# One-hots built on ScalarE, and three smaller rearrangements, in a two-layer graph kernel

### What does this kernel compute?

```python
def _L0_gnn_ref(node_features, edge_index, edge_features, W1, b1, W2, b2, W3, b3, W4, b4):
    edge_input = jnp.concatenate([node_features[src_idx], node_features[tgt_idx], edge_features], axis=-1)
    h = jax.nn.relu(edge_input @ W1 + b1)
    messages = h @ W2 + b2
    aggregated = jax.ops.segment_sum(messages, tgt_idx, num_segments=NUM_NODES)
    g = jax.nn.relu(jnp.concatenate([node_features, aggregated], axis=-1) @ W3 + b3)
    return node_features + g @ W4 + b4

def _L1_gnn_ref(x, W, attn_src, attn_dst, edge_index, edge_type):
    h_all = jnp.einsum('nf,rof->rno', x, W).reshape(r, n, h, d)
    h_src, h_dst = h_all[edge_type, src], h_all[edge_type, dst]
    scores = jnp.einsum('ehd,hd->eh', h_src, attn_src) + jnp.einsum('ehd,hd->eh', h_dst, attn_dst)
    scores = jnp.where(scores > 0, scores, NEG_SLOPE * scores)
    amax = jnp.maximum(jax.ops.segment_max(scores, dst, num_segments=n), 0.0)
    w = jnp.exp(scores - amax[dst])
    w = w / (jax.ops.segment_sum(w, dst, num_segments=n) + 1e-12)[dst]
    return jax.ops.segment_sum(h_src * w[..., None], dst, num_segments=n).reshape(n, h * d)

x = _layernorm(x + _L0_gnn_ref(x, edge_index, edge_attr_64, ...), axis=-1)
x = _layernorm(x + _L1_gnn_ref(x, ..., edge_index, edge_type_8), axis=-1)
```

### What does the change do?

Tables stage: TensorE begins with the node tables, and the step table matmuls come after node tiles 1, 2 and 3, with the matching VectorE work; GpSimd's zeroing of the 128 x 10240 accumulator comes after the step tables. Stage 1: the buffer `pt` is given twice the room, so that its halves lie apart. Score weights: 16 matmuls of 256 columns against a padded block matrix and two transposes replace 64 instructions of 16 columns, and the `emask` comparison moves behind them. Second stage: ScalarE builds the one-hots from `relu(1 - abs(d - iota))`, four steps at a time, and spreads `dl` and `cont`; the per-type axis of the score table becomes the innermost one; the one-hots are transposed three steps later. Last stage: GpSimd adds the residual and ScalarE normalises.

```diff
                     pool.affine_select(out=upper[:, :], ...)
-                    pool.memset(m.agg[:, :, :], 0.0).then_inc(consts, 1)
+                    pool.wait_ge(steps_in, 1)
+                    pool.memset(m.agg[:, :, :], 0.0)
...
+                    dve.wait_ge(in_x, 48)
+                    for t in range(NT):
+                        target_rows(t)
+                        if t == 1:
+                            step_counts()
+                        if t == 2:
+                            step_ranges()
+                        if t == 3:
+                            step_tables()
...
+                    pe.wait_ge(in_x, 48)
+                    for t in range(NT):
+                        tables(t)
+                        if t == 1:
+                            pe.wait_ge(consts, 7)
+                            pe.wait_ge(counted, 1)
+                            mm(pn[0:NT, 0:1], cnt[:, 0:NT], m.ones[:, 0:1], start=True, stop=True)
...
-            pt = psum(ctx, "pt", [P, 2, 2, P])
+            pt = psum(ctx, "pt", [P, 2, 4, P])
...
+                    pool.memset(blks[:, :, :], 0.0).then_inc(blks0, 1)
                     pool.memset(blk[:, :, :], 1.0).then_inc(blk0, 1)
...
+                    for c in range(2):
+                        do(dve.tensor_copy(blks[:, c, :].rearrange("p (r w) -> p r w", r=R)[:, :, 0:2 * H],
+                                           blk[:, c, :].unsqueeze(1).to_broadcast([P, R, 2 * H])))
...
+                    for r in range(R):
+                        for c in range(2):
+                            last = mm(pd[:, 0:D], blks[:, c, r * P:(r + 1) * P], wn[:, r, c, :],
+                                      start=(r + c == 0), stop=(r == R - 1 and c == 1))
+                    last.then_inc(vT_made, 1)
+                    pe.wait_ge(vT_out, 1)
                     for f in range(2):
-                        for r in range(R):
-                            for c in range(2):
-                                last = mm(pv[:, (f * R + r) * 16:(f * R + r + 1) * 16], wn[:, r, c, f * P:(f + 1) * P],
-                                          blk[:, c, :], start=(c == 0), stop=(c == 1))
+                        last = pe.transpose(pv[:, f * P:(f + 1) * P], vT[:, f * P:(f + 1) * P], m.ident[:, :])
...
-                        def one_hot(j):
-                            if j == 0 and (now or prev):
-                                wait_count(dve, s["one_hots_wide"], n * 4)
-                                dve.wait_ge(s["node_max_in"], n) if prev else None
-                            dve.tensor_scalar(oh[:, 1 - b, j, :], iota_b[:, :], m.dl[:, bass.ds((n + 1) * GU + j, 1)], None,
-                                              ALU.is_equal).then_inc(s["one_hots"], 1)
...
                                 do(dve.tensor_reduce(raw[:, 0, :].rearrange("p (u h) -> p u h", u=GU)[:, js, :],
-                                                     sd8[:, js, :].rearrange("p u (r h) -> p u h r", r=R), AX.X, ALU.add))
+                                                     sd8[:, js, :].rearrange("p u (h r) -> p u h r", r=R), AX.X, ALU.add))
...
+                        def distances(k):
+                            for i in range(4):
+                                last = nc.scalar.activation(away[:, k % 2, i, :], m.iota[:, :], ACT.Abs, scale=-1.0,
+                                                            bias=m.dl[:, bass.ds((n + 1) * GU + 4 * k + i, 1)])
+                            last.then_inc(s["distances"], 1)
+
+                        def one_hots(k):
+                            if k == 0:
+                                wait_count(act, s["one_hots_wide"], n * 4)
+                                if prev:
+                                    act.wait_ge(s["node_max_in"], n)
+                            act.wait_ge(s["distances"], (n + 1) * 4 + k + 1)
+                            nc.scalar.activation(oh[:, 1 - b, 4 * k:4 * k + 4, :], away[:, k % 2, :, :], ACT.Relu, scale=-1.0,
+                                                 bias=m.ones[:, 0:1]).then_inc(s["one_hots"], 1)
+
                         if now:
                             turned(1, n, b)
-                            for k in range(4):
+                            nc.scalar.activation(sc[:, 1, :]..., m.dl[:, bass.ds(n * GU, GU)]..., ACT.Copy).then_inc(s["targets_spread"], 1)
+                            if not isinstance(n, int) or n > 0:
+                                act.wait_ge(s["node_max"], n)
+                            nc.scalar.activation(cb[...], m.cont[:, bass.ds(n * GU, GU)]..., ACT.Copy).then_inc(s["cont_spread"], 1)
+                        if nxt:
+                            distances(0)
+                        for k in range(2):
+                            if now:
                                 widen(k)
+                            if nxt:
+                                one_hots(k)
+                                distances(k + 1)
+                        if now:
                             copy(dT[:, :], pq[:, 1, :], s["scores_turned"], s["targets_copied"])
+                            widen(2)
+                        if nxt:
+                            one_hots(2)
+                        if now:
                             copy(rl[:, 0, :], pm[:, 0, :], s["step_max_turned"], s["step_max_0"])
+                        if nxt:
+                            distances(3)
+                        if now:
                             copy(rl[:, 1, :], rlf[:, :], s["step_max_rest"], s["step_max_1"])
                         if nxt:
+                            one_hots(3)
                             turned(0, n + 1, 1 - b)
                         if now:
                             copy(mx[:, 0, :, :], bw[:, :, :], s["node_max"], s["node_max_0"])
+                            widen(3)
                             copy(mx[:, 1, :, :], mxf[:, :, :], s["node_max_rest"], s["node_max_1"])
...
                         for j in range(GU):
-                            if nxt and j:
-                                turn(j - 1)
+                            if nxt and j >= 3:
+                                turn(j - 3)
                             if prev:
                                 messages(j)
...
-                    def add_x1(t):
-                        dve.wait_ge(f_mul, t + 1)
-                        dve.tensor_tensor(y[:, t, :], y[:, t, :], m.xs[:, t, :], ALU.add).then_inc(f_add, 1)
...
+                @block.gpsimd
+                def _(pool):
+                    for t in range(NT):
+                        pool.wait_ge(f_mul, t + 1)
+                        pool.tensor_tensor(y[:, t, :], y[:, t, :], m.xs[:, t, :], ALU.add).then_inc(f_add, 1)
...
+                    def normalise(f):
+                        act.wait_ge(f_rstd, 2 * f + 2)
+                        for t in range(f * FT, (f + 1) * FT):
+                            nc.scalar.activation(y[:, t, :], y[:, t, :], ACT.Identity, bias=std[:, 2, t:t + 1],
+                                                 scale=std[:, 1, t:t + 1]).then_inc(f_made, 1)
```

More of the change, by code:

```diff
@@ L439, in _ @@
                     dve.sem_inc(counted, 1)
[L441 to L469, removed]
+                    def step_counts():
+                        dve.wait_ge(pe_step, 1)
+                        do(dve.tensor_copy(col[:, 0:2], pn[0:NT, 0:2]))
+                        do(dve.tensor_tensor(col[:, 2:3], col[:, 1:2], col[:, 0:1], ALU.subtract))
+                        do(dve.tensor_scalar(coli[:, 0:1], col[:, 2:3], float(2 * P - 1), None, ALU.add))
+                        do(dve.tensor_scalar(coli[:, 1:2], coli[:, 0:1], 8, None, ALU.arith_shift_right))
+                        do(dve.tensor_scalar(col[:, 3:4], coli[:, 1:2], 2.0, None, ALU.mult))
+                        dve.sem_inc(tiles_in, 1)
@@ new lines, in step_ranges @@
+                    def step_ranges():
+                        dve.wait_ge(pe_step, 2)
+                        do(dve.tensor_copy(col[:, 4:5], pn[0:NT, 2:3]))
+                        do(dve.tensor_tensor(col[:, 5:6], col[:, 4:5], col[:, 3:4], ALU.add))
+                        do(dve.tensor_scalar(col[:, 6:7], col[:, 4:5], float(-P), float(-E), ALU.mult, ALU.add))
+                        do(dve.tensor_tensor(col[:, 7:8], col[:, 6:7], col[:, 0:1], ALU.add))
+                        dve.wait_ge(consts, 7)
+                        do(dve.tensor_scalar(sel[:, 0, :], steps_f[0:NT, :], col[:, 4:5], None, ALU.is_ge))
+                        do(dve.scalar_tensor_tensor(sel[:, 1, :], steps_f[0:NT, :], col[:, 5:6], sel[:, 0, :], ALU.is_lt, ALU.mult))
+                        do(dve.tensor_scalar(sval[:, :], steps_f[0:NT, :], float(P), col[:, 7:8], ALU.mult, ALU.add))
+                        do(dve.tensor_tensor(sval[:, :], sval[:, :], sel[:, 1, :], ALU.mult))
+                        dve.sem_inc(sel_in, 1)
@@ new lines, in step_tables @@
+                    def step_tables():
+                        dve.wait_ge(pe_step, 3)
```

(115 more changed lines are left out.)

9 lines of the change are left out of this document (1 added, 8 removed).

### What does the profiler show before the change?

How to read it: one execution, slowest core, us unless ns; L and a number is a source line. 1 busy time by engine, 2 the same in 40 slices (tenths; PEclk the granted TensorE clock), 3 DMA queues, 4 the chain that set the end, 5 groups by cost and what they waited for, 6 DMA issues and landing times. The chain is left out here.

```text
span 1713.3 us, 33254 instructions
## 1 busy us (share of the span) xinstructions
PE 1417.1 (83%) x8350; PEld 1001.6 (58%) x8351; DVE 1210.1 (71%) x2456; ACT 698.8 (41%) x1644; POOL 778.6 (45%) x788
## 2 busy tenths in 40 slices
PE   2979999999999999779996999757777777777771
PEld 1447776676767777535555888635555555555550
DVE  5349999999999999833434222357787787778778
ACT  0347777777777777502211122222222212222210
POOL 2026666666666666400001000177666666666630
PEclk9989999999999999989997999858888888898886
DMA  3337676766667676680000243433333333333441
GB/s 121 98 109 190 198 195 192 197 187 195 187 197 191 192 197 189 134 288 1 1 1 0 102 152 132 135 104 97 93 83 82 88 85 86 84 93 82 81 46 60
DMA packets 156186, 211.78 MB, mean 124 GB/s; under 512 B 65444, under 2 KB 116840, under 8 KB 155368
## 3 DMA queue, kind: packets, MB, share of 16 engines
q0 software_dynamic: 45056, 139.90, 30.2%
q1 hardware_dynamic: 107672, 64.97, 13.1%
q10 hardware_dynamic: 3408, 6.29, 1.0%
HBM read 181.66 MB, written 29.43 MB: 123 GB/s over the span
## 5 line engine op out<-in xcount | busy, mean ns | idle before, releaser
L611 POOL DMA_INDIRECT G<-A_table,ixr x352 | 392.1, 1114 | 201.9 <-DVE hb L653 95.3
L1187 POOL DMA_INDIRECT G<-L_table,ixr x352 | 352.8, 1002 | 180.6 <-issue 96.2
L1425 PE MATMUL pw<-G,ohf 128*128 128x264 f32 x704 | 277.5, 496 | 84.7 <-DVE G L1236 62.1
L749 PE MATMUL pz<-w1e,ep 128*128 128x512 f32 x704 | 235.1, 415 | 8.6 <-DVE G L645 7.9
L645 DVE TENSOR_TENSOR G<-pz,G 128x1024 f32<-128x1024 f32 x176 | 215.0, 1222 | 29.5 <-PE pz L751 16.9
L751 PE MATMUL pz<-B,ohT 128*128 x704 | 220.1, 394 | 0.0
L763 PE MATMUL pp<-hb,oh 128*128 128x512 f32 x616 | 174.1, 404 | 31.3 <-DVE hb L653 31.2
L1425 PEld LDWEIGHTS pw<-G,ohf 128*128 128x128 f32 x704 | 130.4, 228 | 117.0 <-issue 61.8
L653 DVE SCALAR_TENSOR_TENSOR hb<-G,hb 128x1024 fp32r<-128x1024 f32 x154 | 188.0, 1221 | 2.0
L708 ACT ACTIVATE hb<-G 128x1024 fp32r<-128x1024 f32 x154 | 161.1, 1046 | 1.7 <-DVE G L645 1.7
L763 PEld LDWEIGHTS pp<-hb,oh 128*128 128x128 f32 x616 | 110.2, 188 | 80.7 <-DVE hb L653 40.0
(11 more groups left out here) (204 smaller groups left out, 1999.7 us busy)
## 6 DMA issues: line engine op xcount, KB each, us to landing
ef<-in_efT SPq DMA_DIRECT2D x178, 128.0 KB, 3.2
L_table<-row SPq DMA_DIRECT2D x20, 1056.0 KB, 4.6
G<-A_table,ixr POOLq DMA_INDIRECT x352, 3.7
G<-L_table,ixr POOLq DMA_INDIRECT x352, 2.8
A_table<-Ab ACTq DMA_DIRECT2D x20, 256.0 KB, 2.0
meta_b<-in_meta SPq DMA_DIRECT2D x184, 4.0 KB
xT<-in_xT SPq DMA_DIRECT2D x1, 2560.0 KB
xTs<-in_xT SPq DMA_DIRECT2D x1, 2560.0 KB, 15.1
```

The costliest lines, as they stand in the source:

```text
L611: pool.indirect_dma_start(G[:, j % GR, :], None, A_dram, bass.IndirectOffsetOnAxis(ap=ixr[:, j:j + 1], axis=0)).then_inc(g_in[j % GR], 16)
L749: mm(z, ep[:, j // CE % 2, j % CE * P:(j % CE + 1) * P], m.w1e[:, w, :], start=(w == 0), stop=False)
L1187: pool.indirect_dma_start(G[:, b, j, :], None, T_dram, bass.IndirectOffsetOnAxis(ap=ixr[:, b, j:j + 1], axis=0)).then_inc(g_in[b][j], 16)
L1425: last = mm(pw[:, j // 2 % 2, 0:ROW], ohf[:, 1 - b, j, :], G[:, 1 - b, j, :], start=(j % 2 == 0), stop=(j % 2 == 1))
```

### How long did it take before?

| | |
|---|---|
| time, median of 3 runs (lowest to highest) | 1716.08 us (1711.8 to 1719.99) |
| the profiled execution: its own time, its span | 1715.47 us, 1713.3 us |
| busy over the span: TensorE, weight loads, VectorE, ScalarE, GpSimd | 83%, 58%, 71%, 41%, 45% |
| tables stage: first count ends; step tables done; first node table matmul | 17.97 us; 35.3 us; 35.31 us |
| second stage, 1126 to 1660 us: VectorE, TensorE, ScalarE, GpSimd busy | 411.04, 400.90, 125.14, 343.26 us of 534 |
| second stage: granted TensorE clock | 0.84 |
| from 1677 us to the end at 1713.3: VectorE, ScalarE, GpSimd busy | 30.82, 2.77, 0.00 us |
| score weight matmuls (line 1080): 64 of 16 columns; idle before them | 13.8 us; 9.8 us |

### What did the forecast say?

The prediction took the second stage, with VectorE's queue nearly full in mid-group, to decide. Gains of 44 us there, 4 in tables, 3 in score weights and 10 in the last stage sum to 61 us: 1655 us, range 1622 to 1700.

### Faster or slower?

The edit saved 2.8% of the run time.

The changed kernel takes 1667.72 us (median of four runs, 1666.4 to 1669.12) against 1715.64 us (1711.8 to 1719.99); the ratio is 0.972, 95% interval 0.9695 to 0.9745. The profiled execution's span fell from 1713.3 to 1665.7 us, 47.6 us.

| from ... to | before, us | after, us | change |
|---|---|---|---|
| start ... first gather of layer 0 (tables) | 112.3 | 100.6 | -11.7 |
| ... last sum of layer 0 | 611.0 | 612.3 | +1.3 |
| ... last node normalised | 195.4 | 195.1 | -0.3 |
| ... first typed-row matmul (score weights) | 26.7 | 22.1 | -4.6 |
| ... last typed-row matmul | 153.2 | 150.8 | -2.4 |

The account below looks back on a forecast made before the run.

Parts of the forecast that it names:

- The main cause: Second stage: VectorE, busy 411 of 534 us, works through the middle of each group almost without a gap.
- The four terms of the sum: Savings forecast by part: second stage 44 us, tables stage 4, score weights 3, last stage 10; sum 61 us.
- The second stage: Second stage: 3.9 us a group leaves VectorE; counted gain 2.0 us a group, 44 us over 22 groups.
- about half of the 3.9 us: Second stage: this part of VectorE's relief lies where VectorE then waits for a matmul or a copy.
- a delay in ScalarE's queue: Second stage: four distances stand ahead of one rounding copy on ScalarE and cost about 0.7 us a group.
- the waits for TensorE as left alone: Second stage: about 5 us a group of VectorE waits for TensorE and weights, not touched by the change.
- The tables stage: Tables: cast freed from zeroing, counts 8 us sooner, node tables before step tables; 4 us gain after limits.
- The fear that the later zeroing would slow the node tables: Tables stage: the zeroing comes back later and the input may limit, so only 4 us was counted.
- The score weights: Score weights: the change saves 3 us of 13.8.
- The last stage: Last stage: 8.4 and 6.9 us leave VectorE, busy 30.8 of 36.3 us, less a longer tail: 10 us.
- Slower: Second stage: ScalarE's in-order queue holds up several links, a group grows by 1.5 us; 1734 us, chance 0.08.

### Why was the prediction right in direction and too large in size?

The forecast was 1655 us, within 1622 to 1700, and the kernel took 1667.72 us, a ratio of 0.972 (0.9695 to 0.9745). The main cause of the result is the one named: in the second stage VectorE's queue set most of the time of a group, work was taken from it, and the group fell from 24.95 to 23.71 us, 26.2 of the 47.6 us that the traces show. With the one-hots alone back on VectorE the kernel took 1682.95 us and a group 24.27 us, so their move gives 0.56 us a group (some 0.69 by the times of the kernels) and the shorter reductions, the spreads moved to ScalarE and the later transposes give 0.68. The four terms of the sum missed their sizes by 4 to 18 us, two of them too large, by 24 us together, and two too small, by 12. That the total missed by 13 us only is in part luck.

- The second stage, forecast 2.0 us a group and 44 us, gave 1.25 and 26.2 us. What leaves VectorE was sized well: 3.6 us a group by busy time, 3.9 forecast; a reduction fell by 0.39 us, 0.4 forecast. The step that failed is the sum. The forecast gave about half of the 3.9 us to new waits and priced a delay in ScalarE's queue at 0.7 us, but the 2.0 us it counted is the half alone; with the 0.7 us taken off, its own terms give about 1.25 us, what was measured, though relief and waits each came out 0.3 us smaller and these two errors cancel. Of the 3.6 us, about 2.3 us a group turned into new waits, the 0.5 us of that delay among them and most of the others for TensorE.
- What those waits hang on was not in the forecast, which took the waits for TensorE as left alone by the change. TensorE's granted clock in the stage fell from 0.84 to 0.78. TensorE stands idle for 2.2 us between two groups (mean of 21 borders; 2.8 before) and then runs its first steps at half clock, 1.2 GHz, for some 5 us, and the scores wait for these steps. The kernel before ran them at half clock too (in the first 12 us after a group's last score step, 6.1 us a group at 0.50 before and 6.7 after); in the rest of a group the time at 0.50 rose from 1.4 to 3.4 us. With the one-hots back on VectorE the clock was 0.81, so about half of the fall came with the other edits. With four useless matmuls in the idle time between groups the first steps ran at full clock, the clock of the stage was 0.93, a group 22.42 us and the kernel 1641.56 us. That is 26 us less than the changed kernel, as much as the whole second stage had gained. What the same matmuls would give the kernel before was not run, so how much of the 26 us the change itself lost stays open. The Trainium skill's "TensorE: Matmul & The Clock Gate", section on the HAM clock gate, says that the slow clock is the resting state and that activity releases it; these traces agree, with 0.50 after the idle time and 1.00 once it was filled.
- The delay in ScalarE's queue came from four distances (the first half of building a one-hot, |d - iota|) that stand between the two rounding copies of the step maxima. It was forecast at 0.7 us a group and cost that much: with these four done earlier, in ScalarE's idle time, the group was 0.71 us shorter and the kernel took 1652.03 us. In part that is luck: VectorE's direct wait was only 0.5 us of it, and 0.2 us came back in the stretch behind it; 0.4 us came at the end of the group, while TensorE's clock in the stage rose from 0.78 to 0.81. With the distances out of the way, the move of the one-hots is worth 1.27 us a group (24.27 less 23.00). So both causes, TensorE's clock and ScalarE's queue, are shown, each by a run of its own; what share the clock has in the second, and whether the two gains add up, stays open.
- The tables stage gave 11.7 us where 4 was forecast, and for another reason than the one put first. The forecast saw VectorE's cast of the edges' targets, 8.46 us, stretched by GpSimd's zeroing of 8.62 us beside it and put its release first, the new order second. The cast did fall to 0.33 us. But with the zeroing put back beside it, and the cast at 8.49 us again, the kernel took 1665.45 us: with the new order the release is worth nothing. The order gives the gain; what the release alone would give in the old order was not run. TensorE's first node table matmul starts when the inputs have landed, at 20.9 us, and no longer behind the step tables at 35.3 us; the counts that are made from the cast are needed only after two node tiles, at 29.8 us. The fear that the later zeroing would slow the node tables did not come true: VectorE's work beside it took as long as without it (0.69 and 0.68 us).
- The score weights were forecast at 3 us and gave 4.6 us up to the first row matmul and 2.4 us more in the row matmuls. The term left out the clock. The 64 instructions of 16 columns took 13.8 us at a granted clock of 0.50 throughout, and the row matmuls behind them began at half clock as well, which the forecast put at nothing. The 32 passes of 256 columns took 8.7 us busy, at 0.85 in their stretch, and the rows ran at 1.00 from the start. What the 64 instructions take at full clock no run shows.
- The last stage gave 3.7 us where 10 was forecast. The step that failed is taking the whole 8.4 us of adds and 6.9 us of normalisation as relief: VectorE's busy time in the stage fell by 7.9 us (30.4 to 22.5), and VectorE ended 7.2 us sooner after the stage's start. The rows of its groups overlap: before, they add up to 37.6 us in 30.4 us of busy time, so 15.3 us of rows were less than 15.3 us of its queue. GpSimd's adds slowed VectorE's products beside them from 0.40 to 0.64 us a tile; with the adds back on VectorE the products took 0.40 us and the stage 32.7 us against 31.3 us, so the adds' move is worth 1.4 us of the 8.4. The rest of the change, above all the move of the normalisation, gives by difference the other 2.3 us of the 3.7. ScalarE takes 0.58 us a tile where VectorE took 0.41, and its last eight take 4.0 us, begun only as VectorE ends; from VectorE's end to the end of the kernel it is now 7.5 us, 4.0 before. That this tail grew by 3.5 us was not the miss: the forecast's 10 us leaves 5.3 us for it.
- Slower was given 0.08, for a ScalarE queue that holds up several links by 1.4 to 2 us each. One link was held up, by 0.5 us of VectorE's waiting.

### What carries over to other kernels?

When work is taken from the engine that looks full, ask what the next engine in the chain does with the time: look up the granted clock of TensorE in each stretch, and whether it comes out of idle time into work that others wait for. A few matmuls in such an idle stretch can be worth more than the work that was moved. In an in-order queue, put long blocks of free work in front of a wait that is known to be long, never between two links of a chain.

### What did the runs show of the hardware that was not expected?

What work of GpSimd does to VectorE's work beside it depends on the kind of instruction. A GpSimd zeroing of 8.6 us stretched a VectorE cast from int32 to fp32 in SBUF from 0.33 to 8.46 us, to the end of the zeroing. The same zeroing, placed beside VectorE's additions from PSUM and its subtractions in SBUF, left them at 0.69 and 0.68 us. GpSimd's additions of two tensors stretched VectorE's products in SBUF from 0.40 to 0.64 us. "Advanced Engine Details and Errata" of the Trainium skill, Mode Summary of the VectorE performance modes, says that VectorE's second SBUF port is shared with GpSimd, so that GpSimd's instructions and VectorE's two-port ones block each other; the cast agrees, with 8.46 against 0.33 us.
